# Self-attention mask added on VectorE inside the row maximum, causal masking of the weights on GpSimd, inputs transposed on the host

### What is the reference?

```python
# causal block (L0): query x, key and value ctx
scores = jnp.einsum('bhqd,bhkd->bhqk', q, k) / jnp.sqrt(jnp.float32(D_K))
allowed = j < i + mask                      # mask is 0
scores = jnp.where(allowed, scores, NEG_INF)
attn = jax.nn.softmax(scores, axis=-1)
attn = attn.at[:, :, 0, :].set(0.0)
...
x = layer_norm(query + ctx @ Wo + bo, ln1_g, ln1_b)
out = layer_norm(x + relu(x @ W1 + b1) @ W2 + b2, ln2_g, ln2_b)
# self block, then cross block (L1): the same attention with
scores = jnp.where(mask == 0, -1e9, scores)
...
t2 = mha(tgt, tgt, tgt_mask);        x = layer_norm(tgt + t2)
t2 = mha(x, enc_output, src_mask);   x = layer_norm(x + t2)
return layer_norm(x + linear(relu(linear(x))))
```

### What does the change do?

- Self tasks: the product with `sm_q` is gone from the first pass. `reduce_unit` adds the mask on VectorE in a two-input instruction with an accumulated maximum, one for each head (two for a unit), which also writes the sum back to the bank. The second pass keeps its mask product; the transposed mask `sm_k` is made on GpSimd from a transposed mask that the host supplies, so the four TensorE transposes and the ScalarE copy of each self task are gone.
- Causal tasks: the product with `causal_k` is gone from the second pass. GpSimd sets the masked weights to zero after the exponential, one instruction for each unit, and `pv` waits for it. The row sum of the first query is kept above zero by one small VectorE instruction in place of another.
- The four instructions of the split of the maxima go from VectorE to GpSimd; the maximum is no longer negated (the stack holds -1 instead of 1).
- `x` and `ctx` are also given transposed, so causal tasks have no input transposes and no ScalarE copy of them.
- The first loads are smaller and in another order, the stacks are zeroed on VectorE and ScalarE, the last task's second feed-forward half uses another bank, and 18 products whose result is not used are put between the last task's steps.
- `AT` is written anew for all tasks (the order of the tasks is the same). The table is left out here.

```diff
             def scores(n, u):
-                if l == SELF:
-                    nc.tensor.matmul(dst[:, :], ident_b[:],
-                                     sm_q[BATCH[n] % 2][:, qt:qt + 1, :].broadcast_to([P, 2, TOKENS]),
-                                     start=True, stop=False)
...
             def scores_t(n, u):
-                if l == CAUSAL:
-                    nc.tensor.matmul(dst[:, :].rearrange("p (h q) -> p h q", h=heads_in)[:, :, 0:P],
-                                     ident_b[:], causal_k[:, :].rearrange("p (a k) -> p a k", a=1)
-                                     .broadcast_to([P, heads_in, P]), start=True, stop=False, skip_group_check=True)
...
             def reduce_unit(n, u):
+                if u == 0 and n >= 2:
+                    dve.wait_ge(*split_pool.upto(n - 2))
                 dve.wait_ge(*s_pe.upto(n, u))
-                nc.vector.tensor_reduce(neg_max[n % 2][:, qt, h0:h0 + heads_in],
-                                        s_bank(n, u)[:, :].rearrange("p (h k) -> p h k", h=heads_in),
-                                        axis=AX.X, op=ALU.max, negate=True).then_inc(s_dve.sem, 1)
+                if LAYER[n] == SELF:
+                    for e in range(2):
+                        ins = nc.vector.tensor_tensor_reduce(
+                            out=s_bank(n, u)[:, e * TOKENS:(e + 1) * TOKENS],
+                            in0=s_bank(n, u)[:, e * TOKENS:(e + 1) * TOKENS],
+                            in1=sm_q[BATCH[n] % 2][:, qt, :], scale=1.0, scalar=LOWEST, op0=ALU.add, op1=ALU.max,
+                            accum_out=row_max[n % 2][:, qt, h0 + e:h0 + e + 1])
+                else:
+                    ins = nc.vector.tensor_reduce(row_max[n % 2][:, qt, h0:h0 + heads_in],
+                                                  s_bank(n, u)[:, :].rearrange("p (h k) -> p h k", h=heads_in),
+                                                  axis=AX.X, op=ALU.max)
+                ins.then_inc(s_dve.sem, 1)
...
             def times_wo(n):
+                if n == N - 1:
+                    pe.wait_ge(*s_dve.upto(n))
+                    keep_streaming(13)
...
+            def keep_streaming(times):
+                for _ in range(times):
+                    nc.tensor.matmul(S_BANK[0][:, :], ident_b[:],
+                                     causal_q[:, :].rearrange("p (a k) -> p a k", a=1).broadcast_to([P, 4, P]),
+                                     start=True, stop=True)
...
         @block.gpsimd
+            def split_max(n, g):
+                nc.gpsimd.tensor_copy(part[:, :, 0, :], src).then_inc(split_pool.sem, 1)
+                pool.wait_ge(*split_pool.upto(n, 4 * g))
+                nc.gpsimd.tensor_tensor(rest, src, part[:, :, 0, :], ALU.subtract).then_inc(split_pool.sem, 1)
+                pool.wait_ge(*split_pool.upto(n, 4 * g + 1))
+                nc.gpsimd.tensor_copy(part[:, :, 1, :], rest).then_inc(split_pool.sem, 1)
+                pool.wait_ge(*split_pool.upto(n, 4 * g + 2))
+                nc.gpsimd.tensor_tensor(part[:, :, 2, :], rest, part[:, :, 1, :], ALU.subtract)\
+                    .then_inc(split_pool.sem, 1)
...
+            def causal_zeros(n, u):
+                pool.wait_ge(*t_act.upto(n, u))
+                kt, h0, heads_in = unit_of(CAUSAL, u)
+                kt = 1 - kt
+                block = p_sb[:, kt, h0:h0 + heads_in, kt * P:(kt + 1) * P]
+                nc.gpsimd.affine_select(out=block, in_=block, compare_op=ALU.is_gt, fill=0.0, base=0,
+                                        pattern=[[0, heads_in], [1, P]], channel_multiplier=-1)\
+                    .then_inc(zero_pool.sem, 1)
...
+            def mask_turned(n):
+                nc.gpsimd.tensor_scalar(sm_k[b % 2][:].rearrange("p t q -> p (t q)"),
+                                        smt_int[:].rearrange("p t q -> p (t q)"), 0.0, -BIG,
+                                        ALU.is_equal, ALU.mult).then_inc(mask_pool.sem, 1)
```

More of the change, by code:

```diff
@@ L21 @@
 EPS = 1e-5
+TINY = 1e-30
+LOWEST = -3e38
 BIG = float(2 ** 100)
 ONE_ONE = float(np.array([0x3F803F80], np.uint32).view(np.float32)[0])
+NEG_ONES = float(np.array([0xBF80BF80], np.uint32).view(np.float32)[0])
 SCALE = float(1 / np.sqrt(np.float32(DK)))
@@ L52 @@
 FFNS = [l in FFN for l in LAYER]
+FFN_TASKS = [n for n in range(N) if FFNS[n]]
 FFN_NO = [sum(FFNS[:n]) for n in range(N)]
 AT = [
[6 rows of a table removed]
-     "add": 55, "pv0": 56, "stats": 56, "centre": 57, "norm": 58, "t_add": 68, "t_stats": 70, "pv1": 71,
-     "t_centre": 72, "t_norm": 76, "o0": 77, "o1": 81, "heads": 83, "wo": 86, "x": 94, "up0": 98, "up1": 102,
-     "down": 107},
[6 rows of a table removed]
-     "a_up1": 70, "stats": 71, "centre": 74, "norm": 77, "pv0": 82, "t_add": 89, "pv1": 91, "t_stats": 91,
-     "t_centre": 93, "o0": 95, "o1": 100, "t_norm": 101, "heads": 104, "wo": 108, "x": 126, "up0": 128, "up1":
-     132, "down": 137},
[6 rows of a table removed]
-     92, "a_up1": 94, "add": 97, "stats": 99, "centre": 103, "norm": 106, "pv0": 116, "t_add": 119, "t_stats":
-     121, "t_centre": 123, "t_norm": 126, "pv1": 127, "o0": 130, "o1": 139, "heads": 146, "wo": 150, "x": 168,
-     "up0": 171, "up1": 175, "down": 180},
@@ L314, in upto, with attention_program @@
         return self.sem, (self.before[n] + (self.each[n] if i is None else i + 1)) * self.by
-def attention_program(nc, x, ctx, key_mask, self_mask, w4, w1, w2, bias_col, bias_row, out):
+def attention_program(nc, x, x_t, ctx_t, key_mask, self_mask, self_mask_t, w4, w1, w2, bias_col, bias_row, out):
     es = ExitStack()
@@ L348, in attention_program @@
         v_sb = [sb(f"v_sb{k}", [P, TILES, VCOLS]) for k in range(3)]
-        neg_max = [sb(f"neg_max{k}", [P, TILES, HEADS]) for k in range(2)]
+        row_max = [sb(f"row_max{k}", [P, TILES, HEADS]) for k in range(2)]
         max_rest = [sb(f"max_rest{k}", [P, TILES, HEADS]) for k in range(2)]
@@ L375, in attention_program @@
         after_self = [sb(f"after_self{b}", [P, TILES, D]) for b in range(BATCHES)]
-        result = [sb(f"result{k}", [P, TILES, D]) for k in range(2)]
-        x_in = [sb(f"x_in{k}", [P, TILES, D]) for k in range(4)]
-        ctx_in = [sb(f"ctx_in{k}", [P, TILES, D]) for k in range(3)]
+        x_in = [sb(f"x_in{b}", [P, TILES, D]) for b in range(BATCHES)]
         xc_t = [sb(f"xc_t{b}", [P, 2, TOKENS]) for b in range(BATCHES)]
@@ L399, in t_bank, with up_bank @@
             return T_BANK[(FIRST_UNIT[n] + u) % 2]
+        def up_bank(n, half):
+            return O_BANK if n == N - 1 and half == 1 else TAIL_BANK
         def resid_source(n):
             l, b = ORDER[n]
-            return {CAUSAL: x_in[b % 4], SELF: after_causal[b], CROSS: after_self[b]}[l]
+            return {CAUSAL: x_in[b], SELF: after_causal[b], CROSS: after_self[b]}[l]
         def first_norm(n):
@@ L436, in attention_program, with after_first @@
         buffers_set = [sem(f"buffers_set{k}") for k in range(3)]
-        x_loaded = [sem(f"x_loaded{k}") for k in range(4)]
-        ctx_loaded = [sem(f"ctx_loaded{k}") for k in range(3)]
-        sm_loaded = sem("sm_loaded")
-        out_stored = [sem(f"out_stored{k}") for k in range(2)]
-        in_pe, in_act = signals("in_pe"), signals("in_act")
+        zeroed = [sem(f"zeroed{k}") for k in range(3)]
+        x_loaded = [sem(f"x_loaded{b}") for b in range(BATCHES)]
+        t_loaded = [sem(f"t_loaded{b}") for b in range(BATCHES)]
+        sm_loaded, smt_loaded = sem("sm_loaded"), sem("smt_loaded")
+        out_stored = sem("out_stored")
+        def after_first(name):
+            return signals(name, lambda n: int(LAYER[n] != CAUSAL))
+        in_pe, in_act = after_first("in_pe"), after_first("in_act")
         qk_pe, part1_act, rest_dve = signals("qk_pe"), signals("part1_act", 2), signals("rest_dve", 2)
@@ L468, in attention_program @@
         tln_dve, tln_pool = ffn_signals("tln_dve", 7), ffn_signals("tln_pool", 2)
-        SET = (5, 5, 4)
+        SET = (4, 4, 3)
         def constant_rows(eng, k):
-            for i, (what, is_) in enumerate(((stacks[k][:, :, :, :].bitcast(f32), 0.0),
-                                             (k_stack[k][96:ROWS_T].bitcast(f32), ONE_ONE),
+            eng.wait_ge(zeroed[k], 1)
+            for i, (what, is_) in enumerate(((k_stack[k][96:ROWS_T].bitcast(f32), NEG_ONES),
                                              (q_stack[k][0:1].bitcast(f32), ONE_ONE), (v_sb[k][:], 1.0),
@@ L544, in store @@
                 sp.wait_ge(*tln_dve.upto(n))
-                sp.dma_start(tokens(out, BATCH[n]), result[BATCH[n] % 2][:]).then_inc(out_stored[BATCH[n] % 2], 16)
+                sp.dma_start(tokens(out, BATCH[n]), x_in[BATCH[n]][:]).then_inc(out_stored, 16)
             def load_rest(n):
-                if n == 0:
+                if n == 1:
                     sp.dma_start(row[:, 3:NROW, :], row_view[:, 3:NROW, :]).then_inc(row_loaded, 16)
                     sp.dma_start(km_int[:], key_mask).then_inc(km_loaded, 16)
-                if n == 1:
```

(164 more changed lines are left out.)

209 lines of the change are left out of this document (107 added, 102 removed), and 338 rows, old and new, of the table AT.

### What does the profiler show before the change?

How to read it: one execution, slowest core, us unless ns; L and a number is a source line. 1 busy time by engine, 2 the same in 40 slices (tenths; PEclk the granted TensorE clock), 3 DMA queues, 4 the chain that set the end, 5 groups by cost and what they waited for, 6 DMA issues and landing times.

```text
span 565.9 us, 10727 instructions
## 1 busy us (share of the span) xinstructions
PE 508.9 (90%) x3888; PEld 339.5 (60%) x3888; DVE 407.4 (72%) x1093; ACT 313.1 (55%) x633; POOL 126.4 (22%) x195
## 2 busy tenths in 40 slices
PE   3476999999999999999999999999999988999854
PEld 1343757767766776675766567565666655665433
DVE  6158557798677888578788887788697879786431
ACT  1121575565556465655666656675566676576711
POOL 8541022131033021211230310222020232112110
PEclk9998799999999999999999999999999999999986
DMA  4977055323025236145244233334234234500000
GB/s 127 131 155 138 3 70 83 44 33 44 2 31 75 31 49 83 22 42 63 49 44 49 48 40 46 45 38 59 31 40 58 40 45 47 57 11 12 12 9 10
DMA packets 48612, 28.51 MB, mean 50 GB/s; under 512 B 2200, under 2 KB 48176, under 8 KB 48560
## 3 DMA queue, kind: packets, MB, share of 16 engines
q1 hardware_dynamic: 48560, 27.82, 34.8%
HBM read 7.22 MB, written 1.05 MB: 15 GB/s over the span
## 4 chain that ended last, share of the span: by engine, by line
PE 63%; DMA 18%; DVE 6%; ACT 4%; SPq 3%; POOL 3%; issue 2%; POOLq 0%; ACTq 0%; DVEq 0%
DMA stacks<-qk_part 13%; PE bank L679 9%; PE bank L740 9%; PE bank L723 9%; PE bank L791 6%; PE bank L805 5%; PE bank L715 4%; DMA stacks<-max_rows 4%; PE bank L671 4%; PE bank L627 3%; SPq L533 3%; PE bank L754 3%; PE bank L675 2%; ACT p_sb L910 2%; DVE neg_max L976 2%
## 5 line engine op out<-in xcount | busy, mean ns | idle before, releaser
L976 DVE TENSOR_REDUCE neg_max<-bank 128x2 f32<-128x512 f32 (+1 forms) x352 | 232.3, 683 | 52.8 <-PE bank L679 51.9
L910 ACT ACTIVATE p_sb<-bank 128x512 f32<-128x512 f32 x352 | 204.1, 597 | 77.5 <-PE bank L723 72.6
L679 PE MATMUL bank<-stacks 96*128 96x256 bf16 (+1 forms) x768 | 137.5, 268 | 2.1 <-DMA stacks<-qk_part 2.1
L723 PE MATMUL bank<-stacks 128*128 128x256 bf16 (+1 forms) x768 | 133.9, 265 | 5.8 <-ACT p_sb L910 4.0
L679 PEld LDWEIGHTS bank<-stacks 96*128 96x128 bf16 x768 | 73.0, 100 | 39.3 <-issue 7.5
L723 PEld LDWEIGHTS bank<-stacks 128*128 128x128 bf16 x768 | 69.2, 98 | 41.3 <-ACT p_sb L910 10.4
L740 PE MATMUL bank<-p_sb,v_sb 128*32 128x512 f32 (+1 forms) x768 | 85.5, 562 | 2.8 <-ACT p_sb L910 2.3
L917 ACT ACTIVATE ot_sb<-bank 128x512 f32<-128x512 f32 x48 | 28.7, 597 | 71.0 <-PE bank L740 71.0
L671 PE MATMUL bank<-sm_q,ident_b 128*128 128x512 bf16 x128 | 48.6, 380 | 1.3 <-DMA stacks<-qk_part 1.3
L715 PE MATMUL bank<-sm_k,ident_b 128*128 128x512 bf16 x128 | 48.7, 380 | 0.5 <-ACT p_sb L910 0.3
L740 PEld LDWEIGHTS bank<-p_sb,v_sb 128*32 128x32 f32 x768 | 21.3, 109 | 40.1 <-issue 39.1
(11 more groups left out here) (96 smaller groups left out, 636.6 us busy)
## 6 DMA issues: line engine op xcount, KB each, us to landing
stacks<-qk_part SPq DMA_DIRECT2D x144, 128.0 KB
sm_int<-self_mask SPq DMA_DIRECT2D x8, 256.0 KB, 6.5
w_sb<-w SPq DMA_DIRECT2D x3, 512.0 KB, 7.8
x_in<-x SPq DMA_DIRECT2D x8, 128.0 KB, 4.3
ctx_in<-ctx SPq DMA_DIRECT2D x8, 128.0 KB, 4.5
out<-result SPq DMA_DIRECT2D x8, 128.0 KB, 1.8
row<-bias_row SPq DMA_DIRECT2D x1, 960.0 KB, 14.1
stacks<-max_rows SPq DMA_DIRECT2D x48, 12.0 KB
```

The costliest lines, as they stand in the source:

```text
L679: mm = nc.tensor.matmul(dst[:, e * keys:(e + 1) * keys], q_stack[n % 3][0:ROWS_S, h0 + e, qt * P:(qt + 1) * P], k_stack[n % 3][0:ROWS_S, h ...
L723: mm = nc.tensor.matmul(dst[:, e * qs:(e + 1) * qs], k_stack[n % 3][0:ROWS_T, h0 + e, kt * P:(kt + 1) * P], q_stack[n % 3][0:ROWS_T, h0 + ...
L910: nc.scalar.activation(p_sb[:, kt, h0:h0 + heads_in, q0:TOKENS], t_bank(n, u)[:, :].rearrange("p (h q) -> p h q", h=heads_in), ACT.Exp, sc ...
L976: nc.vector.tensor_reduce(neg_max[n % 2][:, qt, h0:h0 + heads_in], s_bank(n, u)[:, :].rearrange("p (h k) -> p h k", h=heads_in), axis=AX.X ...
```

### How long did it take before?

| | us |
|---|---|
| median of 3 runs | 565.66 (564.23 to 567.48) |
| profiled execution, its own time | 567.62 |
| its span | 565.9 |
| TensorE busy in the span | 508.9 (90%) |
| VectorE busy | 407.4 (72%) |
| ScalarE busy | 313.1 (55%) |
| GpSimd busy | 126.4 (22%) |

### What did the forecast say?

The prediction took TensorE to bound the kernel in its middle, with VectorE becoming the second bound. It took 25 us for the middle and 8 for start and end off 566, giving 533 us, with a range of 512 to 553 us.

### Did it help?

New time over old: 0.9345, so faster.

The changed kernel takes 529.34 us (median of four runs, 527.35 to 531.25) against 566.57 us for the kernel before, run beside it: a ratio of 0.9345, with a 95% interval of 0.9294 to 0.9396. That is 37.2 us less. One execution further down, of the kernel that leaves the self mask out of its first pass, took 537.69 us at a lower granted clock than the others of that kernel (0.978 against 0.984 to 0.989), and its median and ratio leave it out.

The account below looks back on a forecast made before the run.

Parts of the forecast that it names:

- That TensorE bounds the middle, and that a product occupies it for its spacing and not its duration: Middle, 300 to 400 us: TensorE busy 97.23 us; a 512-column mask product costs about 0.22 us, not 0.38.
- 48 us in all: TensorE's predicted loss: 28 us self mask products, 14 us causal ones, 6 us short transposes of masks and inputs.
- That VectorE would gain 22 us, to 430: Whole kernel: VectorE loses 35 us of splits and 84 us of reductions, gains 141 us of two-input instructions; about 430 us.
- That VectorE would become the second bound and cap the gain at 25 of 48 us: Middle: VectorE over 95% busy if all 48 us came out, imperfect interlocking with TensorE, so about 25 us gained.
- That GpSimd's new work hides: Weight zeroing and splits bring GpSimd from 22% to some 45%, which the timetable can hide.
- The start, 4 us: Kernel start: it loses its input transposes, estimated to save 4 us.
- The end, 4 us: Last feed-forward part: it should run at the full clock, estimated to save 4 us.
- 25 + 4 + 4: Whole kernel: predicted gains of about 25 us in the middle, 4 us at the start and 4 us at the end.

### Why was the prediction right, and where its steps were not?

**The main cause.** The kernel became 37.2 us faster mainly because TensorE has fewer mask products. Put back on TensorE in the changed kernel, the self mask of the first pass costs 17.4 us, the causal mask of the second pass 4.2 us, and both together 22.4 us. That it is TensorE's products and not what VectorE does in their place is shown by two kernels that both reduce a self unit with one instruction: with the mask product in the first pass 548.1 us, with no mask there 529.2 us. The other 14.8 us come from the rest of the change (timetable, start, host layouts, split on GpSimd, end). Moving the split of the maxima back to VectorE cost the changed kernel 6.8 us; the other parts were not measured alone.

**That TensorE bounds the middle, and that a product occupies it for its spacing and not its duration.** Right. The prediction took 0.22 us for a mask product of 512 columns and 48 us in all. Summed from the starts (each form of matmul at the lower quartile of the time to the next start), TensorE's work went from 404.8 to 363.0 us, and 18 new products at the end put 4 us back, so some 46 us were taken away. The changed kernel has the same spacing, in the second pass of a self unit:

```profile
303.00 0.38 PE L706 MATMUL bank<-sm_k,ident_b 128*128 128x512 bf16 x1
...
303.22 0.38 PE L710 MATMUL bank<-stacks 128*128 128x256 bf16 x2
...
303.44 0.38 PE L670 MATMUL bank<-stacks 96*128 96x256 bf16 x2
```

The Trainium skill, page "TensorE: Matmul & The Clock Gate", section "Back-to-back issue gap", puts the isolated gap of a 512-column matmul at about 216 ns and a sustained one at about 131 ns; the trace here agrees with the first, 0.22 us, even with further matmuls right behind.

**That VectorE would gain 22 us, to 430.** Wrong; this is the term that was mis-sized. The prediction priced a head at 0.55 us, the sum plus its readout one behind the other. In the trace the readout of one head runs under the sum of the next, so the two heads of a unit take 0.86 us to the end of the second readout, 0.43 a head, and the next instruction starts after 0.72. At 0.43 us the 256 heads take 110 us (an estimate from this unit) where the prediction had 141, most of its error. VectorE ends at 393.4 us, 14 us below the kernel before. That the accumulating instruction is two, the sum and a readout of the accumulator, is also what the Trainium skill says on the page "VectorE: DVE Perf Modes", section "Two Vector instructions with no wait between them"; the trace agrees, with 256 readouts of 141 ns.

**That VectorE would become the second bound and cap the gain at 25 of 48 us.** The size was near for the masks (22.4 us came of 41.2 us of work, the difference between both products on TensorE and neither), the cause was not. VectorE is busy for 82.93 us of the stretch from 300 to 400 us, not over 95. With the self mask left out of the first pass, VectorE had 18.6 us less to do and the kernel took 529.2 us, the same. VectorE can bound a stretch, though. With the accumulating sums alone put into the kernel before, under its old timetable, 26.8 us of TensorE work went away and only 6.9 us of time; in the first passes of five of its eight self tasks VectorE was busy for 96 to 98% (16.89 of 17.20 us in the seventh). The changed timetable spreads the sums of the seventh over 22.6 us, with VectorE busy for 83%, and holds it at 80 to 90% in all eight. This makes the new timetable the likely reason why the move pays 17.4 us there; the timetable was not tried alone, so it is not shown. That the split went to GpSimd is hardly the reason. With the split back on VectorE the changed kernel lost 6.8 us, but in its profile 6.5 of 9.2 us are lost before the 97th of the 352 exponentials, where most causal tasks lie; from there to the 337th it took 300.5 us against 299.1, with VectorE busy for 89% against 83%.

**Where the other half of the removed work went.** Into gaps between TensorE's matmuls: with both products on TensorE the span has 144.8 us beside the work summed from the starts, without them 164.7. No single wait holds these 20 us. TensorE's waits (at its weight loads) for the exponentials that free the two banks of the second pass, with both products on TensorE (score, causal mask and self mask product):

```profile
PEld bank L721 <- ACT p_sb L915: 7.3, 20, 0.8
PEld bank L717 <- ACT p_sb L915: 7.3, 22, 0.5
PEld bank L713 <- ACT p_sb L915: 2.2, 7, 0.5
```

and in the changed kernel (score and self mask product):

```profile
PEld bank L710 <- ACT p_sb L903: 18.9, 51, 1.0
PEld bank L706 <- ACT p_sb L903: 3.4, 12, 0.6
```

That is 16.8 against 22.3 us, 5.5 of the 20; the causal mask product stood ahead of its scores and took a part of the wait. Waits for the stacks' DMAs ahead of the first pass of causal tasks grew by about as much, from 3.5 to 8.1 us at the weight loads. The rest was not traced to a cause, and whether a third bank or another order of the steps would win it back was not tried.

**That GpSimd's new work hides.** Only in part. GpSimd is at 40%, as forecast (45%). But with its zeroing of the causal weights gone and the product back, 13.4 us more of TensorE work cost 4.2 us of time, so the move returned a third of what it took off TensorE. Most causal tasks lie early, where TensorE also waits for stack DMAs; which wait takes the gain was not isolated, and with an uncertainty of 4.0 us the 4.2 us are only just a gain. With the self mask also back on TensorE, the same step costs 5.0 us (22.4 less 17.4).

**The start, 4 us.** Too small and in the end too large. The first scores come 10.0 us earlier (22.05 against 32.01), since the first projections wait for no transpose and copy, and GpSimd no longer zeroes stacks between two tasks. But by the 25th of the 352 exponentials the lead is 0.7 us: the tasks behind are held by the DMAs of their stacks, which take 9 to 10 us to land, and TensorE waits and then runs at 1.2 GHz for some us. How much of the 10 us survives was not measured alone.

**The end, 4 us.** Mis-sized: it gave about 1.5 us. From the turn of the last task's outputs to the end of the span it is 24.2 us before (541.66 to 565.9) and 22.7 after (505.03 to 527.7). The last up and down products now run at the full clock, as forecast. The kernel before, where 16 down products take 3.75 us:

```profile
553.72 2.07 PE L791 MATMUL bank<-x_t,w_sb 128*128 128x256 f32 x4 [0.93 <-ACT hid_t L934]
556.81 3.75 PE L805 MATMUL bank<-w_sb,hid_t 128*128 128x128 f32 x16 [1.02 <-ACT hid_t L934]
```

and the changed kernel, where they take 2.02 us:

```profile
510.20 2.97 PE L795 MATMUL bank<-causal_q,ident_b 128*128 128x512 bf16 x13
...
513.00 1.95 PE L807 MATMUL bank<-w_sb,hid_t 128*128 128x128 f32 x16
...
517.57 1.97 PE L783 MATMUL bank<-x_t,w_sb 128*128 128x256 f32 x8
...
520.55 2.02 PE L807 MATMUL bank<-w_sb,hid_t 128*128 128x128 f32 x16 [0.37 <-ACT hid_t L929]
```

From the turn of the last normalised tile to the end it is 11.1 us where it was 16.4 (549.51 to 565.9). But the first row shows the price: 13 unused products stand ahead of the down product of the task before the last, which starts at 513.00 although its inputs were there at 510.8. VectorE has the first steps of that task's second normalisation ahead of the end of the last task's first one in its order, and so the last task waits too. This is read from the trace; the products were not taken out alone.

**The sum.** 25 + 4 + 4 was forecast, 37 came. It was near because the removed mask products returned about what was forecast (22.4 for 25), though not for the reason given, which makes it partly luck. Everything else gave 14.8 us where 8 were booked: moving the split back cost 6.8 us, and the split's move and the new timetable had no term of their own.

### What carries over to other kernels?

Price a matmul by the spacing of starts, and then expect only part of it back: of 41 us of products taken off TensorE, 22 us became time, although TensorE was "97% busy". Before you load another engine, ask how full it is in the stretch that gets the load, and not on average: VectorE was busy for 96 to 98% of the first pass of most self tasks under the old timetable and for 80 to 90% under the new one, and the move of the self mask was worth 6.9 us with the first and 17.4 with the second. And find the stretch where an experiment loses its time before you name the reason: the split on VectorE looks like a matter of VectorE's fullness in the middle and is mostly one of the first tasks. A head start at the beginning is worth only what the DMAs of the following tasks let through.

### What did the runs show of the hardware?

- A two-input sum with accumulated maximum, 256 float32 columns from a bank, takes 449 ns, and its accumulator's readout 141 ns; with two in a row, the next sum starts with the readout of the one before (both at 303.44 us), 0.34 us after the previous sum's start.
- GpSimd sets a masked block of 128 partitions x 256 float32 to zero in 412 ns and one of 512 in 644 ns. Turning 128x512 int32 into a bf16 mask takes it 1936 ns; VectorE does the same in 418 ns.
- A split instruction of 128x16 costs GpSimd 199 to 230 ns and VectorE 175 to 193 ns, 9 to 16% less.
